# Reading state slots from 16 rows, with 257-column state rows and head norms by ScalarE rsqrt, in an eight-core recurrent layer

### What is the reference?

```python
def _ln(x, w, b):
    m = jnp.mean(x, axis=-1, keepdims=True)
    v = jnp.mean((x - m) ** 2, axis=-1, keepdims=True)
    return (x - m) * jax.lax.rsqrt(v + EPS) * w + b
...
t = jnp.tanh(xxx @ maa_w1).reshape(B, L, 5, -1)
m = jnp.einsum('blfd,fdc->blfc', t, maa_w2)
...
w = time_decay + jnp.tanh(xw @ decay_w1) @ decay_w2
w = jnp.exp(-jnp.exp(w)).reshape(B, L, H, S)
r, k, v = xr @ Wr.T, xk @ Wk.T, xv @ Wv.T          # each (B, L, H, S)
g = jax.nn.silu(xg @ Wg.T)
def step(s, inp):
    k_l, v_l, w_l, r_l = inp
    a = k_l[..., :, None] * v_l[..., None, :]
    out = jnp.einsum('bhs,bhst->bht', r_l, faaaa * a + s)
    s_new = a + w_l[..., None] * s
    return (s_new, out)
...
gm = jnp.mean(y, axis=-1, keepdims=True)
gv = jnp.mean((y - gm) ** 2, axis=-1, keepdims=True)
y = ((y - gm) * jax.lax.rsqrt(gv + EPS)).reshape(B, L, C) * gn_w + gn_b
x = x + y * g @ Wo.T
xc = _ln(x, ln2_w, ln2_b)
...
rr = jax.nn.sigmoid(xr2 @ fWr.T)
kk = jnp.square(jax.nn.relu(xk2 @ fWk.T))
x = x + rr * (kk @ fWv.T)
```

### What was edited?

- The slot of v is fetched from 16 partitions, each repeated to 8, instead of from 8 partitions, each repeated to 16. For this the channels of v, k and r are permuted on the host, and ScalarE writes each v group in four half-height copies instead of one copy.
- A state row holds four columns of 257 instead of 1 + 4 x 256. The first element of each is written by ScalarE (`first`), and ScalarE also takes the last column out (`carry`); both were GpSimd copies.
- The head norm's 1/sqrt is ScalarE's Abs_reciprocal_sqrt and four small GpSimd operations (one Newton step) instead of one GpSimd power. A one-element activation of that function stands ahead of `centre`.
- The sum of the two parts of y is formed by two matmuls with the centring matrix in `centre`, with ScalarE copying one part, instead of a VectorE addition and one matmul.
- The row repetition of `spread` is two ScalarE operations instead of one.
- The order list is new. It computes two mixes together (`wv`, `kr`), moves fetches, and holds extra warm-up matmuls (`warm`).

```diff
+SUM_BY_ACT = range(GROUPS)
...
-        ("fetch", 0, 0, 0), ("fetch", 0, 0, 1), ("fetch", 0, 0, 2), ("stats", 1, 0), ("stats", 1, 1), ("norm", 1, 0),
...
+        ("stats", 1, 0), ("warm", 4), ("fetch", 0, 0, 0), ("fetch", 0, 0, 1), ("stats", 1, 1), ("norm", 1, 0),
+        ("norm", 1, 1), ("turn", 1, 0), ("shift", 1, 0), ("turn", 1, 1), ("shift", 1, 1), ("fetch", 0, 0, 2),
+        ("low_rank", 0), ("mix", 0, "wv", 0), ("warm", 4), ("mix", 0, "wv", 1), ("warm", 4), ("warm", 4),
+        ("mix", 0, "kr", 0), ("project", 0, 0, "v"), ("stats", 1, 2), ("project", 0, 1, "v"), ("project", 0, 2, "v"),
...
-        xxx = sb("xxx", [P, G, N])
+        v_late = sb("v_late", [P, 2, Q, 1 + N])
+        xxx = v_late[:, 0, :, 1:1 + N]
...
-        v_all = [sb("v_first", [P, Q, N]), xxx]
+        v_all = [sb("v_first", [P, 2, Q, 1 + N]), v_late]
...
-        state, carried = sb("state", [P, BUFS, 1 + Q * N]), sb("carried", [P, G, SLOTS, Q])
+        state, carried = sb("state", [P, BUFS, Q * (1 + N)]), sb("carried", [P, G, SLOTS, Q])
...
                 if n >= BUFS:
                     sp.wait_ge(red_done, n - BUFS + 1)
                     sp.wait_ge(carry_set, min(n - BUFS + 1, G * SLOTS))
-                runs = v_all[b][32 * i + g:32 * i + 32:G, :, :].rearrange("p q t -> p (q t)")
-                repeated = runs.unsqueeze(1).to_broadcast([HG, HEAD, Q * N])
-                sp.dma_start(state[:, n % BUFS, 1:1 + Q * N], repeated).then_inc(v_in[n % BUFS], 16)
-
-            def rows(s):
+                runs = v_all[b][G * (i % 2) + g::HG, i // 2, :, :].rearrange("p q t -> p (q t)")
+                repeated = runs.unsqueeze(1).to_broadcast([HEAD, HG, Q * (1 + N)])
+                sp.dma_start(state[:, n % BUFS, :], repeated).then_inc(v_in[n % BUFS], 16)
+
+            def rows(s, h):
...
-                    sp.dma_start(v_rows[32 * q:32 * q + 32, s % 2, :], v_all[b][g::G, q, :]).then_inc(v_rows_in[s % 2], 16)
+                    sp.dma_start(v_rows[32 * q + HEAD * h:32 * q + HEAD * h + HEAD, s % 2, :],
+                                 v_all[b][64 * h + g:64 * h + 64:G, h, q, 1:1 + N]).then_inc(v_rows_in[s % 2], 16)
...
-                                            state[:, n % BUFS, q * N:q * N + N], start=(i == 0), stop=(i == SLOTS - 1))
+                                            before(n)[:, q, :], start=(i == 0), stop=(i == SLOTS - 1))
...
                 pe.wait_ge(y_set, s + 1)
-                nc.tensor.matmul(ps_f[:, 0:N], center, fin_y[:, :], start=True, stop=True)\
-                    .then_inc(cen_full, 1)
+                pe.wait_ge(dv_set, s + 1)
+                last = nc.tensor.matmul(ps_f[:, 0:N], center, fin_y[:, :], start=True, stop=s not in SUM_BY_ACT)
+                if s in SUM_BY_ACT:
+                    last = nc.tensor.matmul(ps_f[:, 0:N], center, diag[:, :], start=False, stop=True)
+                last.then_inc(cen_full, 1)
...
-                    nc.scalar.activation(v_all[b][:, g, :], src, ACT.Copy).then_inc(v_set, 1)
+                    for half in range(2):
+                        for into in range(2):
+                            nc.scalar.activation(v_all[b][64 * into:64 * into + 64, half, g, 1:1 + N], src[64 * half:64 * half + 64, :],
+                                                 ACT.Copy).then_inc(v_set, 1)
...
+            def first(b, g, i):
+                n = SLOTS * (G * b + g) + i
+                if n == 0:
+                    act.wait_ge(small_in["later"], 16)
+                if b:
+                    act.wait_ge(carry_set, SLOTS * g + i + 1)
+                act.wait_ge(v_in[n % BUFS], 16 * (n // BUFS + 1))
+                nc.scalar.activation(columns(n)[:, :, 0], (s0, carried)[b][:, g, i, :], ACT.Copy).then_inc(first_set, 1)
+
+            def carry(g, i):
+                n = SLOTS * g + i
+                act.wait_ge(scan_set, Q * n + Q)
+                nc.scalar.activation(carried[:, g, i, :], columns(n)[:, :, N], ACT.Copy).then_inc(carry_set, 1)
+
+            def sum_y(s):
+                if s not in SUM_BY_ACT:
+                    return
+                act.wait_ge(red_done, SLOTS * (s + 1))
+                wait(act, yg_set, s)
+                nc.scalar.activation(fin_y[:, :], ps_y[:, 0:N], ACT.Copy).then_inc(y_set, 1)
+
             def centre(s):
...
             def centre(s):
+                nc.scalar.activation(unread[:, :], eps[:, :], ACT.Abs_reciprocal_sqrt)
...
                 act.wait_ge(var_full, s + 1)
-                nc.scalar.activation(head_var[:, :, :], ps_f[:, 0:TILES * HG].rearrange("p (t h) -> p t h", t=TILES),
-                                     ACT.Identity, bias=eps[:, :]).then_inc(hvar_set, 1)
+                by_tile = ps_f[:, 0:TILES * HG].rearrange("p (t h) -> p t h", t=TILES)
+                nc.scalar.activation(head_var[:, :, :], by_tile, ACT.Identity, bias=eps[:, :]).then_inc(hvar_set, 1)
+                wait(act, hrs_set, s)
+                nc.scalar.activation(head_rs[:, :, :], by_tile, ACT.Abs_reciprocal_sqrt, bias=eps[:, :]).then_inc(first_rs_set, 1)
...
                 act.wait_ge(hrs_set, s + 1)
-                nc.scalar.activation(fin_s[:, :].rearrange("p (t j h) -> p t j h", t=TILES, j=HEAD),
-                                     head_rs[:, :, :].unsqueeze(2).to_broadcast([P, TILES, HEAD, HG]), ACT.Copy)\
-                    .then_inc(rep_set, 1)
+                for t in range(TILES):
+                    nc.scalar.activation(fin_s[:, P * t:P * t + P].rearrange("p (a h e) -> p a h e", a=HG, h=HG),
+                                         head_rs[:, t, :].unsqueeze(1).unsqueeze(3).to_broadcast([P, HG, HG, 2]), ACT.Copy)\
+                        .then_inc(rep_set, 1)
...
                 s, n = G * b + g, SLOTS * (G * b + g) + i
-                before = state[:, n % BUFS, 0:Q * N].rearrange("p (q t) -> p q t", q=Q)
-                after = state[:, n % BUFS, 1:1 + Q * N].rearrange("p (q t) -> p q t", q=Q)
-                if n == 0:
-                    pool.wait_ge(small_in["later"], 16)
+                if n in READ_BY_DVE:
+                    return
                 pool.wait_ge(scan_set, Q * n + Q)
-                if b == 0:
-                    nc.gpsimd.tensor_copy(carried[:, g, i, :], after[:, :, N - 1]).then_inc(carry_set, 1)
-                    pool.wait_ge(carry_set, n + 1)
-                nc.gpsimd.tensor_copy(before[:, :, 0], (s0, carried)[b][:, g, i, :]).then_inc(first_set, 1)
-                if n in READ_BY_DVE:
-                    return
                 pool.wait_ge(first_set, n + 1)
                 if i == 0:
                     pool.wait_ge(r_set, s + 1)
-                nc.gpsimd.tensor_tensor(before, before,
+                nc.gpsimd.tensor_tensor(before(n), before(n),
                                         pr[:, s % 2, :].unsqueeze(1).to_broadcast([P, Q, N]), ALU.mult).then_inc(rs_set, 1)
 
             def variance(s):
                 pool.wait_ge(hvar_set, s + 1)
-                nc.gpsimd.tensor_tensor(head_rs[:, :, :], head_var[:, :, :],
-                                        minus_half[:, :].rearrange("p (t h) -> p t h", t=TILES), ALU.pow)\
-                    .then_inc(hrs_set, 1)
+                pool.wait_ge(first_rs_set, s + 1)
+                nc.gpsimd.tensor_tensor(newton[:, :, :], head_rs[:, :, :], head_rs[:, :, :], ALU.mult).then_inc(newton_set, 1)
+                pool.wait_ge(newton_set, 3 * s + 1)
+                nc.gpsimd.tensor_tensor(newton[:, :, :], newton[:, :, :], head_var[:, :, :], ALU.mult).then_inc(newton_set, 1)
+                pool.wait_ge(newton_set, 3 * s + 2)
+                nc.gpsimd.tensor_scalar(newton[:, :, :], newton[:, :, :], -0.5, 1.5, ALU.mult, ALU.add).then_inc(newton_set, 1)
+                pool.wait_ge(newton_set, 3 * s + 3)
+                nc.gpsimd.tensor_tensor(head_rs[:, :, :], head_rs[:, :, :], newton[:, :, :], ALU.mult).then_inc(hrs_set, 1)
 
             def gated(s):
                 if s == GROUPS - 1:
...
-    jh = np.arange(C).reshape(G, HG, HEAD).transpose(0, 2, 1).reshape(C)
-
-    by_j = np.arange(C).reshape(G, HG, Q, SLOTS).transpose(2, 3, 1, 0).reshape(C)
+    jh = np.arange(C).reshape(G, HG, Q, 2, 2).transpose(0, 2, 3, 1, 4).reshape(C)
+
+    by_j = np.arange(C).reshape(G, HG, Q, 2, 2).transpose(2, 3, 1, 4, 0).reshape(C)
+
...
-        "sel_r": np.stack([(np.arange(32)[None, :] == HG * i + row // HEAD) for i in range(SLOTS)], axis=1)
+        "sel_r": np.stack([(np.arange(32)[None, :] == HEAD * (i // 2) + 2 * head_k + i % 2) for i in range(SLOTS)], axis=1)
```

More of the change, by code:

```diff
@@ L72, in schedule @@
[L72 to L111, removed]
@@ L117, in schedule @@
[L117 to L126, removed]
@@ new lines, in schedule @@
+        ("project", 0, 3, "v"), ("mix", 0, "kr", 1), ("decay", 0), ("mix", 0, "g", 0), ("project", 0, 0, "w"),
+        ("fetch", 0, 0, 3), ("fade", 0, 0), ("stats", 1, 3), ("mix", 0, "g", 1), ("first", 0, 0, 0),
```

(82 more changed lines are left out.)

69 lines of the change are left out of this document (32 added, 37 removed).

### What does the profiler show before the change?

How to read it: one execution, slowest core, us unless ns; L and a number is a source line. 1 busy time by engine, 2 the same in 40 slices (tenths; PEclk the granted TensorE clock), 3 DMA queues, 4 the chain that set the end, 5 groups by cost and what they waited for, 6 DMA issues and landing times. The chain is left out here.

```text
span 256.8 us, 3215 instructions; the slowest of 8 cores (249.1 to 256.8 us)
## 1 busy us (share of the span) xinstructions
PE 208.1 (81%) x1080; PEld 133.3 (52%) x1080; DVE 175.0 (68%) x297; ACT 67.7 (26%) x171; POOL 158.4 (62%) x157
## 2 busy tenths in 40 slices
PE   6858999818939989929879859775869959999995
PEld 2435777505627666626536435344544525745944
DVE  3714246498899999398996699793999920249204
ACT  2213123330301322112323103352132316144230
POOL 2306365537779999877987469985889877021000
PEclk9795799986967999788997979999597999999999
DMA  6996015555551598554495522578554010000002
GB/s 158 291 335 230 0 36 125 126 133 128 130 163 52 128 168 228 131 163 147 109 163 158 173 109 66 130 154 142 158 132 101 4 41 0 3 0 33 11 0 82
DMA packets 9185, 29.78 MB, mean 116 GB/s; under 512 B 1136, under 2 KB 2800, under 8 KB 8144
## 3 DMA queue, kind: packets, MB, share of 16 engines
q1 hardware_dynamic: 8304, 25.01, 38.6%
q10 hardware_dynamic: 864, 4.56, 5.5%
HBM read 10.69 MB, written 1.05 MB: 46 GB/s over the span
## 5 line engine op out<-in xcount | busy, mean ns | idle before, releaser
L1026 POOL TENSOR_TENSOR state<-state,pr 128x1024 f32<-128x1024 f32 x32 | 71.8, 2244 | 2.6
L849 DVE TENSOR_TENSOR state<-state,ps_k 128x1024 f32<-128x1024 f32 x32 | 38.6, 1211 | 19.4 <-DMA state<-v_first 13.7
L862 DVE TENSOR_TENSOR_SCAN state<-ps_k,carried,state 128x256 f32<-128x256 f32 x64 | 42.6, 730 | 0.2
L862 DVE TENSOR_TENSOR_SCAN state<-ps_k,c_later,state 128x256 f32<-128x256 f32 x64 | 42.4, 729 | 0.1
L511 PE MATMUL ps_y<-state,c_later 128*32 128x256 f32 x256 | 20.7, 408 | 8.9 <-POOL state L1026 8.6
L1031 POOL TENSOR_TENSOR head_rs<-head_var,minus_half 128x16 f32<-128x16 f32 x8 | 23.3, 2913 | 1.8 <-ACT head_var L709 1.8
L400 PE MATMUL ps_a<-mixed_r,W_Wr 128*128 128x256 f32 x64 | 20.2, 475 | 0.0
L463 PE MATMUL ps_d<-t_all,c_lora 32*128 32x256 f32 x64 | 16.8, 444 | 4.2 <-DVE mixed_v L830 4.0
L400 PE MATMUL ps_a<-mixed_g,W_Wg 128*128 128x256 f32 x64 | 19.4, 458 | 0.0
L400 PE MATMUL ps_a<-mixed_v,W_Wv 128*128 128x256 f32 x64 | 18.3, 446 | 0.0
L400 PEld LDWEIGHTS ps_a<-mixed_r,W_Wr 128*128 128x128 f32 x64 | 14.9, 241 | 5.4 <-issue 2.7
(11 more groups left out here) (102 smaller groups left out, 312.8 us busy)
## 6 DMA issues: line engine op xcount, KB each, us to landing
state<-v_first SPq DMA_DIRECT2D x16, 512.0 KB
state<-xxx SPq DMA_DIRECT2D x16, 512.0 KB
W_Wv<-in_Wv ACTq DMA_DIRECT2D x1, 1024.0 KB, 10.9
W_Wk<-in_Wk ACTq DMA_DIRECT2D x1, 1024.0 KB, 10.0
...
```

The lines of the kernel that those rows point to most:

```text
L849: nc.vector.tensor_tensor(four, four, ps_k[par][:, 0:N].unsqueeze(1).to_broadcast([P, Q, N]), ALU.mult)\
L862: nc.vector.tensor_tensor_scan(column, ps_k[par][:, N:2 * N], column, (s0, carried)[b][:, g, i, q:q + 1], ALU.mult, ALU.add)\
L1026: nc.gpsimd.tensor_tensor(before, before, pr[:, s % 2, :].unsqueeze(1).to_broadcast([P, Q, N]), ALU.mult).then_inc(rs_set, 1)
```

### How long did it take before?

| what | value |
| --- | --- |
| time, median of 3 runs | 264.13 us (261.1 to 268.46) |
| the profiled execution | 258.56 us, span of its slowest core 256.8 us |
| spans of the 8 cores | 249.1 to 256.8 us |
| busy, TensorE matmul | 208.1 us (81%) |
| busy, VectorE | 175.0 us (68%) |
| busy, GpSimd | 158.4 us (62%) |
| busy, ScalarE | 67.7 us (26%) |
| DMA | 29.78 MB, mean 116 GB/s |

### Did it help?

Change in run time: -13.2%.

With the change the kernel took 228.15 us against 263.24 us before (medians of four), a ratio of 0.868 with a 95% interval of 0.855 to 0.881: about 35 us less. One of the four runs after the change took 257.59 us with the cores of one die at a lower granted clock, and such slow runs, here and in the experiments, are left out of the comparisons (the other three took 227.45 to 228.43 us). Before's profiled execution was its quickest (256.8 us of span), so the two spans differ by 30.7 us only.

The account below looks back on a forecast made before the run. The prediction took the slot stage to be bound by VectorE and GpSimd alternating, with waits between them. Gains of 3.4, 8 and 3 us (14 us) less 4 us for ScalarE gave about 10 us off 264.13: 254 us, range 244 to 266.

Parts of the forecast that it names:

- some 8: Slot stage: of the 19.4 us VectorE's k-by-v product waited for fetched slots, some 8 us gained if 16 partitions shorten the fetch.
- the relief of GpSimd: Slot stage: GpSimd loses the 23.3 us power and 9 us of small copies, net relieved of about 25 us.
- VectorE's addition: Slot stage: VectorE loses the addition, counted as 3.4 us of gain.
- Four small operations per step: Head norm on GpSimd: they replace each 2.9 us power piece, at about 0.2 us each, 7 us in all.
- 3 us for shorter waits on GpSimd: Slot stage: a gain of 3 us for shorter waits on GpSimd.
- ScalarE's cost: ScalarE takes copies, more pieces of v and norms, and table loads; it has room, but they precede r, decay and gate.
- 16 table loads of 1.28 us: ScalarE: two loads per step if inverse root and exponential or tanh evict each other, 20.5 us in all.
- the charge of 4 us: Time lost because ScalarE's added work stands ahead of r, the decay and the gate: 4 us.
- the danger that the prediction named as its other side: Slow fetches, 257-column rows cut into more pieces, ScalarE's queue delaying slots: about 273 us; slower by over 2%, chance 0.14.
- VectorE's own work: Slot stage: it stays nearly whole, so the gain can't exceed what VectorE idles.
- The tail: Last 37 us, the feed-forward part: bound by TensorE at full clock and left alone by the change.

### Why the prediction had the direction and missed the size

The prediction was 254 us, 244 to 266 us, from a gain of about 10 us. The kernel came to 228.15 us from 263.24, a gain of 35 us. The direction was right; the sum was too small by a factor of three and a half.

**The main cause is the fetch of the state slots, and this term was mis-sized.** The prediction took the slot stage to be bound by VectorE and GpSimd in turn and counted "some 8" of the 19.4 us for which VectorE idled for slots, unsure whether reading 16 rows would be quicker. Reading from 16 rows alone, on the kernel before, gave 17.6 us and cut that wait to 4.4 us; going back to 8 rows in the finished kernel cost 37 us and brought the wait to 37.0 us, from 1.2 us. The prediction failed to look at how many DMA engines a fetch kept busy: while slots were fetched, the busy share of the DMA engines stood at 0.51 with 122 GB/s moved, half of the engines, and in the kernel after it stood at 0.94 with 235 GB/s. Two DMAs of 8 rows in place of one of 16, with the same rows read, fell back to a share of 0.50 and a time of 257.3 us. A slot took 4.5 us before and 2.8 us after, and 32 slots 4.3 us apart are 138 us of a stage of 163 us. The Trainium skill states the rule in "DMA: Bandwidth & Descriptors", section "Why a DMA increments its semaphore by 16 and not by 1": a DMA issued from SyncE uses the largest number of engines up to 16 that divides the size of the slowest dimension of source and destination both. By it, 8 rows on one side and 128 partitions on the other give 8 engines, and 16 rows give 16; the trace agrees, with 0.51 and 0.94, and so do the two DMAs of 8 rows at 0.50.

**The sum of independent terms was the wrong form.** The prediction added the fetch, the relief of GpSimd and VectorE's addition as if each stood alone, and gave the new order of stages no term. The fetch alone is 17.6 of the 35 us; the other half came only from the new order and the moved work (the copies on ScalarE, the Newton step, the sum on TensorE) together with it. The order alone cost about 14 us on the kernel before; with the fetch added to it the kernel took 262.6 us, no gain; all of the change but the order took 254.3 us, and the whole of it 228.15 us. VectorE's idle time in the slot stage shows what the parts do together: 22.8 us before, 9.1 with the fetch alone, 32.0 with fetch and order, 15.8 without the new order, 14.4 with the power put back, 39.1 with the fetch put back, and 3.9 us in the finished kernel.

**The relief of GpSimd was right as work and wrong as time.** It was put at 25 us and came to 26.8 us of busy time (158.4 to 131.6). Four small operations per step were put at 0.2 us each, which makes 6.4 us in all and was written as 7; they took 0.20 to 0.22 us each and 6.9 us together. But "3 us for shorter waits on GpSimd" missed what the power was on: the chain of variance, inverse root and transposes, for which TensorE stands in its queue. With GpSimd's power put back into the finished kernel, TensorE waited there for 15.1 us where it waits 5.5, and the kernel took 241.9 us, 14 us more. Under the old order the same wait was 4.0 us, so the trace of before could not show the price. The lists could: over the first three steps the old one gives TensorE 17 other items between the variance and the transposes, the new one 4.

**ScalarE's cost was right as work; what it costs in time stays open for the new order.** 16 table loads of 1.28 us were expected and 17 came (21.8 us); ScalarE's busy time went from 67.7 to 107.1 us. Most of this seems to sit in idle time in the finished kernel, where VectorE waited only 3.6 us for ScalarE's decay. But no run takes the loads out alone, and GpSimd's Newton step waited 10.8 us for ScalarE's root, so the charge of 4 us is neither confirmed nor refuted. In the old order ScalarE's queue does hurt: with all of the change but the order, ScalarE stood 19.9 us at the copy of the first column until slots landed, VectorE waited 10.6 us for ScalarE's decay, and the kernel took about 11 us more than with the fetch alone. That is one part of the danger that the prediction named as its other side, and in the new order it did not come. The other parts did not come: the fetches from 16 rows were not slow, and a row of four columns of 257 was one packet, like one of four columns of 256.

**VectorE's own work** stayed as said: the addition went (3.4 us), 175.0 became 171.1 us. **The tail** was said to be untouched, and is 6 us shorter (52 to 46 us after the last scan): TensorE had 3.6 us less left to do there and idled 2.4 us less. It is not the fetch, as with the fetch put back the tail was 46 us too; it was 49 us with the power back. No run takes it apart further.

One thing was not tried: the moved copies and the sum on TensorE apart from the inverse root. With the fetch and the new order alone the kernel took 262.6 us, and with all of the change but the inverse root 241.9 us. The 21 us between them belong to these two, and no run splits them.
